# Graph network and feed-forward scan: the set-up stage put in another order

## The diff under test

Thirteen parameter transfers and eight of small vectors go from ScalarE's queue to GpSimd's, ahead of the gathers. On VectorE the search comes before the product that makes the keys, and the folding of the feed-forward weights comes behind the degree counting. The stores of three tables go to an earlier place on SyncE's queue, where they stand behind the loads of the first two tiles' edges, which are now part of the set-up block, on SyncE and GpSimd. The h products alternate between two banks of PSUM. In the next block `dinv` is computed at the start, 13 high parts are made before the second tile and the others inside its step, and the low parts are made behind the second tile's one-hots.

```diff
+        def load_edges(eng, engine_type, loaded, k, u, windows):   # moved out of the next block
...
+        def load_edges_sp(sp, k, u):
+            load_edges(sp, mybir.EngineType.SP, ev_loaded, k, u, range(0, 8))
+            load_edges(sp, mybir.EngineType.SP, ev_loaded, k, u, range(8, SP_WINDOWS))
+
+        def load_edges_pool(pool, k, u):
+            load_edges(pool, mybir.EngineType.Pool, ev_loaded_pool, k, u, range(SP_WINDOWS, WPT))
...
-            wt_ps = ps(ph, "wt_ps", [P, KC, D])
-            h_ps = ps(ph, "s_h_ps", [P, 512])
+            h_ps = [ps(ph, f"s_h_ps{i}", [P, 512]) for i in range(2)]
+            wt_ps = xt_ps[:, :].rearrange("p (c d) -> p c d", c=KC)
...
 set-up block, SyncE, behind the load of `starts`:
+                    sp.wait_ge(keys_stored, 16)
+                    sp.wait_ge(start_loaded, 16)
+                    for k in range(2):
+                        load_edges_sp(sp, k, k)
+                    sp.dma_start(src_tab.rearrange("(b p) e -> p b e", p=P), src_f[:, :, :]).then_inc(tabs_stored, 16)
+                    with nc.allow_non_contiguous_dma(reason="two small tables"):
+                        sp.wait_ge(minmax_done, 2)
+                        sp.dma_start(most_tab.rearrange("b p -> p b"), tmax[:, :]).then_inc(tabs_stored, 16)
+                        sp.dma_start(least_tab.rearrange("b p -> p b"), tmin[:, :]).then_inc(tabs_stored, 16)
                     sp.wait_ge(near, WG * (WIN + 1))
                     sp.dma_start(deg_tab.rearrange("t (h e) -> (t h) e", h=2), ...)
                     sp.wait_ge(deg_stored, 16)
                     sp.dma_start(degs_n[:, :], deg_tab[:, :]).then_inc(deg_loaded, 16)
-                    sp.dma_start(src_tab..., most_tab..., least_tab...)
...
 set-up block, ScalarE:
-                    for i in range(L):
-                        if i > 0:
-                            act.dma_start(w_gnn[:, i, :, :], ...)
-                        for j, v in enumerate((gnn_b, gnn_gamma, gnn_beta)):
-                            act.dma_start(rows3[:, i, j, :], v[i:i + 1, :].partition_broadcast(P))
-                    act.dma_start(w_nat[:, :, :], ...)
-                    act.dma_start(fb[:, :], ...)
...
 set-up block, GpSimd, ahead of the gathers:
+                    for i in range(L):
+                        if i > 0:
+                            pool.dma_start(w_gnn[:, i, :, :], ...)
+                        for j, v in enumerate((gnn_b, gnn_gamma, gnn_beta)):
+                            pool.dma_start(rows3[:, i, j, :], v[i:i + 1, :].partition_broadcast(P))
+                    pool.dma_start(w_nat[:, :, :], ...)
+                    pool.dma_start(fb[:, :], ...)
+                    with nc.allow_non_contiguous_dma(reason="vectors onto partitions"):
+                        pool.dma_start(lnw[:, :], ...); pool.dma_start(lnb[:, :], ...)
+                        for i in range(L):
+                            for j, v in enumerate((gnn_gamma, gnn_beta)):
+                                pool.dma_start(cols2[:, i, j, :], v[i, :].rearrange("(k p) -> p k", p=P))
                     pool.wait_ge(dst_stored, 80)
                     pool.wait_ge(idx_made, 1)
                     ... the gathers ...
+                    pool.wait_ge(keys_stored, 16)
+                    pool.wait_ge(start_loaded, 16)
+                    for k in range(2):
+                        load_edges_pool(pool, k, k)
                     roots(pool, rstd_x, mv_x, stat_steps, 0)
...
 set-up block, TensorE:
-                        if t >= 1:
-                            pe.wait_ge(raw_made, t)
+                        if t >= 2:
+                            pe.wait_ge(raw_made, t - 1)
-                            last = nc.tensor.matmul(h_ps[:, 0:D], ...)
+                            last = nc.tensor.matmul(h_ps[t % 2][:, 0:D], ...)
-                        if t == 24:
+                        if t == 30:
                             pe.wait_ge(bound, L)
                             nc.tensor.matmul(wsum_ps, ones_f[:, :], wsum[:, :], start=True, stop=True)
-                            ... transposes of w_nat ...
                     multiply(T - 1)
+                    ... transposes of w_nat ...
...
 set-up block, VectorE:
+                    v.tensor_copy(tile_f[:, :, :], src_part[:, 0, :, :])
                     dve.wait_ge(most_turned, 1)
                     v.tensor_copy(keys[:, :, :, 1], src_part[:, 1, :, :])
+                    for g in range(WG):
+                        ... the search, its junk output now in src_nat ...
+                    v.tensor_copy(idx[:, :], whole[:, :]).then_inc(idx_made, 1)
                     v.scalar_tensor_tensor(keys[:, :, :, 0], dst_f[:, :, :], float(T), tile_f[:, :, :], ALU.mult, ALU.add)
-                    for g in range(WG):
-                        ... the search ...
...
 next block, GpSimd, VectorE, ScalarE:
+                    pool.wait_ge(deg1_ready, 1)
+                    g.tensor_tensor(dinv[:, :], deg1[:, :], neg_half[:, :], ALU.pow).then_inc(dinv_ready, 1)
                     pipeline(pool, T, 6, 2, stage)
...
                             v.tensor_tensor(scale_x[:, :], scale_up[:, 0, :], rstd_x[:, :], ALU.mult)
+                        if isinstance(k, int) and k == 1:
                             for s in range(T):
                                 dve.wait_ge(hi_made, s + 1)
                                 v.scalar_tensor_tensor(h_split[:, s, D:2 * D], state[:, s, :], scale_x[:, s:s + 1], ...)
...
+                            if isinstance(k, int) and k == 1:
+                                high_parts(AHEAD + g * 4, min(AHEAD + (g + 1) * 4, T))
                         if isinstance(k, int) and k == 0:
                             act.wait_ge(scales_made, L + 1)
-                            for s in range(T):
-                                nc.scalar.activation(h_split[:, s, 0:D], state[:, s, :], ACT.Copy, scale=scale_x[:, s:s + 1])
+                            high_parts(0, AHEAD)
```

More of the change, by code:

```diff
@@ L156, in build_gnn_ffn @@
         half = sb(gnn, "half", [P, T])
+        ev = sb(gnn, "ev", [P, 2, WPT, WC, 2])
+        ev_loaded = [sem(f"ev_loaded{u}") for u in range(2)]
+        ev_loaded_pool = [sem(f"ev_loaded_pool{u}") for u in range(2)]
+        def load_edges(eng, engine_type, loaded, k, u, windows):
+            _, first_edges = nc.values_load_multi_w_load_instructions(
+                starts[0:1, bass.ds(k * WPT + windows[0], len(windows))], engines=(engine_type,), min_val=0,
+                max_val=E, skip_runtime_bounds_check_because="a count of edges, so at most E")
+            for j, e0 in zip(windows, first_edges):
+                eng.dma_start(ev[:, u, j, :, :].rearrange("p c k -> p (c k)"),
+                              key_tab[bass.ds(e0, WC * P), :].rearrange("(p c) k -> p (c k)", c=WC))\
+                   .then_inc(loaded[u], 16)
+        def load_edges_sp(sp, k, u):
[3 more added lines that the diff above has]
+            load_edges(pool, mybir.EngineType.Pool, ev_loaded_pool, k, u, range(SP_WINDOWS, WPT))
         def variances(dve, mv, small, base):
@@ L193, in build_gnn_ffn @@
             junk = tile_f[:, :, :].rearrange("p b e -> p (b e)")
+            junk_s = src_nat[:, :, :].rearrange("p b e -> p (b e)").bitcast(F32)
             whole = sb(ph, "whole", [WP, WG])
@@ L264, in _ @@
                     sp.dma_start(degs_n[:, :], deg_tab[:, :]).then_inc(deg_loaded, 16)
[L265 to L271, removed]
                     sp.wait_ge(tabs_stored, 48)
@@ L286, in _ @@
                     act.dma_start(xs[0:LAST, T - 1, :], x[(T - 1) * P:N, :]).then_inc(x_loaded[XC - 1], 16)
-                    for i in range(L):
-                        if i > 0:
-                            act.dma_start(w_gnn[:, i, :, :],
-                                          gnn_w[i, :, :].rearrange("(k p) d -> p k d", p=P)).then_inc(params_loaded, 16)
-                        for j, v in enumerate((gnn_b, gnn_gamma, gnn_beta)):
[L292 to L295, removed]
                     def raw_out(t):
                         act.wait_ge(prod, t + 1)
-                        nc.scalar.activation(state[:, t, :], h_ps[:, 0:D], ACT.Copy).then_inc(raw_made, 1)
+                        nc.scalar.activation(state[:, t, :], h_ps[t % 2][:, 0:D], ACT.Copy).then_inc(raw_made, 1)
                     for t in range(T):
@@ L307, in _ @@
                             raw_out(t - 1)
[L308 to L316, removed]
                     raw_out(T - 1)
-                    act.wait_ge(cols_loaded, 16 * 2 * L)
                 @block.gpsimd
@@ L341, in _ @@
                     pool.wait_ge(const_set, 3)
+                    for i in range(L):
+                        if i > 0:
+                            pool.dma_start(w_gnn[:, i, :, :],
+                                           gnn_w[i, :, :].rearrange("(k p) d -> p k d", p=P)).then_inc(params_loaded, 16)
```

(89 more changed lines are left out.)

## The computation

```python
def gnn(x, W, b, gamma, beta, edge_index):       # three layers, 6250 nodes, 256 features, 200000 edges
    row, col, norm = gcn_norm(edge_index, n)      # self loops added; norm = dinv[row] * dinv[col], dinv = deg ** -0.5
    for i in range(3):
        h = x @ W[i]
        h = segment_sum(h[row] * norm[:, None], col) + b[i]
        x = relu(layernorm(h) * gamma[i] + beta[i])
    return x

def ffn(x, ln_w, ln_b, W, b):                     # 30 iterations
    for _ in range(30):
        h = x + 0.01 * tanh(x)
        h = silu(h)
        x = layernorm(h, ln_w, ln_b) @ W.T + b
    return x

x = x + gnn(layernorm(x), ...)
x = x + ffn(layernorm(x), ...)
```

## The kernel as it stood

| | |
|---|---|
| measured, median of 3 | 3827.68 us (3825.99 to 3828.07) |
| profiled execution, its time / its span | 3824.65 us / 3823.0 us |
| TensorE busy over the span | 3636.1 us (95%) |
| VectorE busy over the span | 2403.0 us (63%) |
| ScalarE's first copy of a turned tile / last product copied out | 39.13 us / 122.16 us |
| degree counting on VectorE (L501, L506) | 82.86 to 126.8 us |
| one tile's one-hots on VectorE (second tile: L700 to L714) | 200.68 to 212.0 us |
| scales on VectorE (L725 to L729) | 176.38 to 177.5 us |
| TensorE's first accumulation (L786) | 208.79 us |
| busy from 200 to 300 us: TensorE / VectorE | 91.95 / 81.77 us |

### Profiler output for the unedited kernel

The page is one execution under the profiler, slowest core; times in us unless marked ns, Lnnn a source line. Parts: engine busy times, 40 slices in busy tenths (PEclk is TensorE's granted clock), DMA queues, the critical chain, the costliest instruction groups (busy, mean ns, idle before and its releaser), DMA issues. The chain is left out here.

```text
span 3823.0 us, 68163 instructions
## 1 busy us (share of the span) xinstructions
PE 3636.1 (95%) x19110; PEld 2463.2 (64%) x19111; DVE 2403.0 (63%) x7268; ACT 1687.5 (44%) x3026; POOL 1658.3 (43%) x1398
## 2 busy tenths in 40 slices
PE   5389999999979999999999989999999999999999
PEld 4245555555544444444444468888888888888888
DVE  8587777777712222225555567777777777777776
ACT  2355555555511111110000066666666666666665
POOL 3233333333200000001111167777777777777776
PEclk8799999999989999999999999999999999999999
DMA  5122232232233333335555320000000000000002
GB/s 171 12 88 87 86 103 87 86 103 88 85 152 135 136 142 142 135 126 176 177 178 178 137 71 0 0 0 0 0 0 0 0 0 0 0 0 0 0 0 67
DMA packets 186459, 281.83 MB, mean 74 GB/s; under 512 B 122037, under 2 KB 167279, under 8 KB 167588
## 3 DMA queue, kind: packets, MB, share of 16 engines
q1 hardware_dynamic: 140788, 178.41, 14.4%
q10 hardware_dynamic: 32368, 100.29, 6.9%
q0 software_dynamic: 13248, 2.49, 0.7%
HBM read 184.44 MB, written 96.66 MB: 74 GB/s over the span
## 5 line engine op out<-in xcount | busy, mean ns | idle before, releaser
L1707 PE MATMUL h_ps<-w_scan,zt 128*128 128x256 f32 x5880 | 1407.6, 379 | 0.0
L1707 PEld LDWEIGHTS h_ps<-w_scan,zt 128*128 128x128 f32 x5880 | 1052.0, 190 | 108.4
L1638 DVE SCALAR_TENSOR_TENSOR state<-h_ps,zrs,b_up 128x256 f32 (+1 forms) x1421 | 621.2, 472 | 390.1 <-PE h_ps L1707 389.7
L1673 POOL TENSOR_TENSOR h<-h,state 128x1792 f32<-128x1792 f32 x210 | 839.0, 3996 | 2.6 <-ACT h L1604 2.6
L786 PE MATMUL f_acc<-h_split,strip 128*128 128x512 f16 x2401 | 588.8, 379 | 0.3 <-POOL strip L651 0.3
L857 ACT ACTIVATE strip<-win_ps 128x588 f16<-128x588 f32 (+1 forms) x539 | 343.3, 638 | 469.4 <-PE win_ps L774 469.3
L1617 ACT ACTIVATE z<-h 128x1792 f32<-128x1792 f32 x210 | 356.7, 1698 | 417.1 <-POOL h L1673 417.1
L1363 PE MATMUL acc<-state,strips 128*128 128x512 f16 x2401 | 527.4, 380 | 13.0 <-DMA strips<-count_tab 13.0
L1363 PE MATMUL acc<-h_split,strips 128*128 128x512 f16 x2401 | 520.1, 380 | 6.6 <-DMA strips<-count_tab 5.5
L1653 DVE BATCH_NORM_STATS2 zst<-z 128x6 f32<-128x256 f32 x1470 | 498.5, 410 | 7.9 <-ACT z L1617 7.9
L1425 ACT ACTIVATE low<-acc 128x256 f32<-128x256 f32 x98 | 37.5, 383 | 998.3 <-PE acc L1363 998.3
(11 more groups left out here) (183 smaller groups left out, 2535.5 us busy)
## 6 DMA issues: line engine op xcount, KB each, us to landing
strips<-count_tab SPq DMA_DIRECT2D x98, 1568.0 KB, 6.6
count_tab<-strip ACTq DMA_DIRECT2D x49, 1568.0 KB, 5.6
ev<-key_tab SPq DMA_DIRECT2D x686, 2.0 KB, 1.8
ev<-key_tab POOLq DMA_DIRECT2D x392, 2.0 KB, 4.5
resid_tab<-yb ACTq DMA_DIRECT2D x49, 128.0 KB, 6.5
resid<-resid_tab SPq DMA_DIRECT2D x1, 6272.0 KB, 21.1
x_in<-in_x_dram ACTq DMA_DIRECT2D x48, 128.0 KB, 6.8
xs<-in_x_dram ACTq DMA_DIRECT2D x6, 896.0 KB, 13.2
```

The lines of the kernel that those rows point to most:

```text
L1638: last = v.scalar_tensor_tensor(scan_h[:, bass.ds((sh % G) * TS + i, 1), :].rearrange("p a d -> p (a d)"), h_ps[j][:, a * D:(a + 1) * D], ...
L1673: nc.gpsimd.tensor_tensor(h2[:, u, :, :], h2[:, u, :, :], scan_h[:, bass.ds((k % G) * TS, TS), :], ALU.add).then_inc(h2_done, 1)
L1707: last = nc.tensor.matmul(h_ps[j][:, a * D:(a + 1) * D], zt[:, u, 4 * j + 2 * a + c, :], w_scan[:, c, :], start=c == 0, stop=c == KC - 1)
```

## Forecast, written ahead of the run

The prediction took the waits for tables and first edges, then VectorE's set-up chain and work order, to bound the first 225 us. Its terms, 39 + 12 = 51 us, gave 3777 us, 3766 to 3795 in 8 of 10 cases.

## On the chip

Run time went down by 1.3%.

| | before | after |
|---|---|---|
| measured, median | 3826.84 us (3825.63 to 3828.07) | 3778.26 us (3777.65 to 3778.72) |
| ratio, 95% interval | | 0.9873 (0.9856 to 0.9890) |
| span of the profiled execution | 3823.0 us | 3777.0 us |
| last product copied out by ScalarE (start) | 122.16 us | 88.61 us |
| first key subtraction on VectorE (L700 / L707) | 164.48 us | 128.47 us |

The kernel takes 48.6 us less (3826.84 - 3778.26); between the two profiled executions it is 46.0 us. The whole gain is made by the start of the fourth tile (241.25 - 195.24 = 46.01 us), and it is 45.9 us at the first transpose of the scan.

A forecast was written before the change was run, and what follows sets the result against it.

The forecast's parts named there:

- The tables ended the old stage: End of set-up: VectorE, done at 130.3 us, could not start the next stage before 152.6 because of two late-issued tables.
- The first edges: Start of the next stage: VectorE waits 11.86 us for the first edges; issued from about 65 us, this wait should vanish.
- The product loop is not what pays: Set-up: the loop of TensorE and ScalarE ends at 122 us, earlier than VectorE, and does not end the stage.
- VectorE's set-up chain: Set-up: what is left as limit; last instruction moves from 130.5 to about 124.5 us, first key subtraction near 125.7.
- The low parts: First key subtraction to third tile's windows on TensorE: new order takes 48 us instead of 60.3, so 12 us less.
- TensorE passes the gain on: Behind the third tile's windows: TensorE is the limit and passes on the gain, 51 us in sum.
- The sum: Whole kernel: 39 us at the first key subtraction plus 12 us up to the third tile, 51 us; 3777 us.
- The risk named: GpSimd's queue: 21 parameter transfers delay the gathers; over 60 us gives about 3840 us, 5 to 15 likelier; slower 0.02.

## Review

### Why the prediction held, and which steps of it missed

**What made the kernel faster.** In the main, VectorE no longer stands between its last set-up instruction and the first tile, where it had waited for two small tables to land and then for the first edges (34.14 us before, 1.13 us after). The rest is the order of the low parts and a little of the product loop. Three of the four have a number from taking each out of the changed kernel alone. With the three tables' stores put back behind the degrees' load the first key subtraction came 18.6 us later (147.04 against 128.47 us) and the span grew by 19.3 us. With the first two tiles' edges loaded in the next block again it came 10.0 us later and the span grew by 12.9 us. With the low parts made before the second tile's one-hots again, the third tile started on TensorE 12.3 us later (0.6 of them from the set-up) and the span grew by 12.6 us. The fourth part, the product loop with two banks and without parameter transfers on ScalarE, brought 7 us when it was made alone in the old kernel (ratio 0.9981, 0.9972 to 0.9991). What this part is worth in the changed kernel was not tried. At the first key subtraction the tables' 18.6, the edges' 10.0 and the loop's 7.6 us add up to 36.2, and the change moved it by 36.0 us (164.48 to 128.47). By the same four kernels, at the start of the fourth tile the tables are worth 18.8, the edges 10.2, the low parts 10.1 and the loop 7.3 us: 46.4 us against 46.0. The differences of whole spans add up to more (19.3 + 12.9 + 12.6 + 6.6 = 51.4 us). From the start of the fourth tile to the first transpose of the scan these executions took between 1979.3 and 1982.0 us, where no kernel differs from the others; why they vary there isn't known.

**The tables ended the old stage: right.** The prediction read this from the gap between VectorE's last set-up instruction and the next stage. The profile has it as SyncE's own wait and as the landing times of the transfers, here of the kernel before (waits of SyncE, then the page of DMA issues of 60 to 160 us: KB each, us from issue to landing):

```profile
SPq L272 <- DMA chunk_least<-tmin: 19.1, 1, 19.1
...
src_tab<-src_f SPq DMA_DIRECT2D x1, 832.0 KB, 4.4
...
chunk_most<-tmax SPq DMA_DIRECT2D x1, 6.5 KB, 14.9
chunk_least<-tmin SPq DMA_DIRECT2D x1, 6.5 KB, 21.8
```

The last 6.5 KB took 21.8 us to land, behind 6.5 KB that took 14.9, where 832 KB took 4.4: the two small tables are stored across their rows, in pieces of four bytes. No run stored them otherwise, so that the pieces are the reason is read from these landing times. The Trainium skill, page "DMA: Bandwidth & Descriptors", section "Rules for kernel authors", says that a transfer whose last dimension isn't contiguous becomes one descriptor per element; the landing times agree. After the change the same store is issued at 89.99 us, later than the 65 us of the forecast, and takes 21.3 us to land, but under the degree counting, 16 us before VectorE's set-up ends.

**The first edges: right.** VectorE had waited 11.86 us for them and now waits for none; the loads were issued from 69.73 us on, as soon as the window starts had come back. With the loads back in the next block the wait was 9.99 us.

**The product loop is not what pays: right.** The forecast was that the loop of TensorE and ScalarE ends neither the old stage nor the new. It ended over 30 us earlier and, made alone, brought 7 us: mostly the 4.10 us for which VectorE had waited for a product of TensorE, and the folding taken out of the way of its counting, so that the tables went out 5.3 us earlier. Nothing else in the stage waited for its end.

**VectorE's set-up chain, forecast 3 us too short.** The prediction put VectorE's last set-up instruction near 124.5 us; its row starts at 127.34 us. Two steps have the wrong size, and a third has the right size for a wrong reason.

- It let the gathers start 1.9 us earlier because the key product (1.89 us) moved behind the search. The search did end at 41.2 us instead of 43.1, but the gathers started at 44.80 us where they had started at 44.21, because the store of the rows' table that they read was now the last to arrive: its last piece was issued at 33.30 us instead of 27.23. With the parameter transfers put back on ScalarE's queue it was issued at 27.30 us and the gathers started at 42.91. So the transfers on GpSimd's queue, which were now issued from 9.49 us on instead of from 24.58, held back SyncE's stores. The loads of x on ScalarE's queue were held back too: the first seven took 23.35 us to issue instead of 17.26. The reading that they share the same DMA engines rests on the load: these were fully busy from 16 to 44 us before the change already (share 1.09 of 16 engines). That ScalarE no longer issues the transfers does not take them off those engines. The Trainium skill, page "DMA: Bandwidth & Descriptors", section "Issuing engines are not separate DMA queues", states that transfers of all issuing engines run on the same 16 DMA engines and interleave; the delayed stores agree.
- It counted the folding's new place, behind the degree counting, as free. There it sends TensorE on eight products on which VectorE waits 3.04 us. In the old kernel the same products ran at 121.96 us right behind the product loop, 1.03 us for four; now TensorE has stood for 33 us, the granted clock from 121 to 126 us is 0.50 (1.2 of 2.4 GHz), and four take 2.07 us. The old chain's wait of 1.20 us for the degrees went in exchange, so the loss is 1.8 us. With the folding moved inside the counting the wait was gone and the last set-up instruction came 2.2 us earlier.
- It had VectorE's wait of 4.10 us for a product of TensorE go because ScalarE no longer issued thirteen us of parameter transfers before its first copy. The wait did go. But with these transfers put back on ScalarE's queue its first copy came at 38.93 us, as in the old kernel (39.13), and VectorE still did not wait. The likely reason is the second bank of PSUM, which both changed kernels have: ScalarE's copies of products follow each other every 1.08 us instead of 1.67, so that TensorE reaches the product in time. No run had the second bank alone.

**The low parts: right, 12 us.** From the first key subtraction to the third tile on TensorE the prediction took 60.3 us before and 48 after. The rows are 59.7 (224.22 - 164.48; the prediction took the end at 224.8) and 47.6 (176.09 - 128.47): 12.1 us. The five parts of the forecast 48 add up to 47.4. What was gained is overlap: TensorE's first accumulation now runs while VectorE is still making low parts, and VectorE waits for nothing between 129 and 188 us.

**"TensorE passes the gain on": right but for 2 us.** At the third tile the gain is 48.1 us, at the fourth 46.0. In the old kernel TensorE came to the third tile straight from the second; now it has stood idle for 4.58 us. Its row names no releaser, but VectorE, behind the low parts, starts on the one-hots of this tile at 174.62 us only. TensorE, after the change and then before, at the start of the third tile:

```profile
176.09 3.30 PE L782 MATMUL win_ps<-hot_key,hot_src 128*128 128x294 f16 x12 [4.58 <-issue]
179.19 2.72 PE L794 MATMUL f_acc<-h_split,strip 128*128 128x512 f16 x6
```

```profile
225.93 0.69 PE L774 MATMUL win_ps<-hot_key,hot_src 128*128 128x294 f16 x4 [0.49 <-ACT strip L857]
226.45 1.46 PE L786 MATMUL f_acc<-h_split,strip 128*128 128x512 f16 x6
```

Six accumulations take 2.72 us instead of 1.46; the granted clock is 0.72 from 171 to 180 us and 0.91 from 180 to 190, where before it was 1.00 in the corresponding stretch (224 to 234 us). The Trainium skill, page "TensorE: Matmul & The Clock Gate", section "What's actually happening", says that a gate passes only half of the clock's pulses when TensorE has been idle; six matmuls at 1.9 times their usual length behind a pause agree. The kernel with the low parts back in their old place has no such pause: its third tile took 17.03 us at a granted clock of 1.00, as in the old kernel (241.25 - 224.22), where the changed kernel took 19.15. So 2.1 us go with the pause. In the other kernels with the same pause the third tile took 18.1 to 19.4 us, a loss of 1 to 2.3 us.

**The sum.** Forecast 39 + 12 = 51 us and 3777 us. Rows: 36.0 + 12.1 - 2.1 = 46.0 us, the difference of the spans to a tenth; the medians differ by 48.6 us, with an interval of about 6 us on each side. That the forecast time was hit to 1.3 us (3778.26 us) is in part luck: an over-estimate of 3 us in the set-up and 2 us at the clock lies beside medians that differ by 2.6 us more than the two profiled executions.

**The risk named.** The danger was that GpSimd's 21 transfers would hold the gathers back in its queue, by over 60 us at worst and more likely by 5 to 15. The last was issued at 24.27 us, 20 us ahead of the gathers; GpSimd then stood idle for 19.82 us. The gathers were held back by 1.9 us (44.80 against 42.91 us with the transfers put back), through the late store and not through GpSimd's queue. And the move brought nothing: with the transfers put back the profiled span was 3776.9 us against 3777.0.

### What to carry to other kernels

Where all engines meet, look for the transfer that landed last, in SyncE's own waits and in the time from issue to landing, not for the longest compute loop: here two tables of 6.5 KB, stored in four-byte pieces, cost 19 us and a loop shortened by 32 us brought 7. A transfer moved to another engine's queue still takes its share of the same DMA engines, so ask which store it will now delay. When one engine's one-off work (here 49 low parts) stands before work that feeds another, put the feeding work first, and count an idle stretch of TensorE with the half clock that follows it.

### What was not expected of the hardware

- The moved parameter transfers delayed the last piece of SyncE's store by 6.1 us (27.23 to 33.30 us) though SyncE's own work was the same; the gathers lost only 1.9 us of it, and the traces don't show why no more.
- `dinv`, the same power of 49 columns on GpSimd, took 10.67 us in the old kernel, with edge loads issued on either side of it, and 8.20 us in the new one at the start of the block. With the edge loads ahead of it again, in the kernel that loads the first edges in the next block, it took 8.76 us. What makes the difference isn't known.
